# New order of the engines' steps ahead of the experts, fewer filler products, and another place for an expert's weights

### What is the reference?

```python
h = tokens(x)                                   # 6x6 patches of 16x16x3 -> 192, + position, class token: 37 rows
h = h + attention0(layernorm(h))                # 12 heads of 64, causal softmax, biases
h = h + bitlinear_ffn(layernorm(h))             # 192 -> 2x512 -> 192, rows rounded to integers, ternary weights
h = h + attention1(layernorm(h))                # 12 heads of 16, rotary, erf(scores)+1 in place of softmax
y = h + attention2(layernorm(h, ln1_g, ln1_b))  # inner x of the last block, which starts from h
def moe(x):                                     # x = layernorm(y, ln2_g, ln2_b)
    topk_w, idx = top_k(x @ Wrouter, 2)         # of 8 experts
    we = scatter(softmax(topk_w))
    return sum(we[:, e] * (gelu(x @ W1[e]) @ W2[e]) for e in range(8))
return h + y + moe(x)                           # h: output of the third step
```

### Which lines change?

The four lists are written anew. The fillers become 25 tokens with 26 products (58 records in all). On GpSimd all of `low2` comes ahead of `hx` and the last `rstd6`. On VectorE the four `low6` come after the last `y6`; on TensorE the four `logits` come after the last `turn6`. The residual products (`resid`) leave the list and run after piece 4 of the experts. Slot 2 of the expert weights lies at the end of SBUF, clear of the attentions' tiles of layers 1 and 2, so that `high2` waits for the end of attention 0 and no more for the scores of attention 2; `high3` takes that wait. `turn6` transposes overlapping columns as the other layers do, and the copy `dup6` falls away. The norms' arithmetic stays.

```diff
+SBUF_END = 229344
+SLOT = 4 * (4 * FF + 2 * FM * D)
...
     "tensor": """
-        qk0.0 turn1.23 scores0.0 val0.01 turn0.0 scores0.1 qk0.1 turn0.1 quant.0 keep_turn0_0.1 val0.23 weight0.0
-        scores0.2 weight0.1 scores0.3 oturn0.0 oproj0.0 turn0.2 oturn0.1 weight0.2 oproj0.1 oturn0.2 turn0.3 oproj0.2
-        rturn.0 weight0.3 rturn.1 up.0 keep_oproj0_1.2 oturn0.3 up.1 keep_oturn0_2.9 oproj0.3 keep_oturn0_2.4 hturn.0
-        rturn.2 keep_oproj0_2.3 down.0 up.2 keep_up_1.3 hturn.1 keep_up_1.4 down.1 rturn.3 keep_oproj0_3.2 up.3
-        keep_hturn_0.8 turn3.01 proj1.0 hturn.23 keep_up_2.1 down.23 scores1.01 turn3.2 keep_hturn_3.1 turn3.3
-        keep_down_2.5 weight1.0 proj1.1 oturn1.0 weight1.1 scores1.2 oturn1.1 oproj1.0 scores1.3 oproj1.1 weight1.2
-        keep_oturn1_0.5 weight1.3 oturn1.2 keep_oturn1_0.2 turn5.0 oproj1.2 turn5.1 keep_oturn1_0.2 oturn1.3 proj2.0
-        oproj1.3 keep_oturn1_1.1 scores2.0 turn5.2 scores2.1 keep_oturn1_2.6 turn5.3 turn2.0 proj2.1 weight2.0 turn2.1
-        scores2.23 weight2.1 oturn2.0 turn2.2 oturn2.1 oproj2.0 weight2.2 turn2.3 oproj2.1 weight2.3
-        keep_oturn2_0.2 turn6.0 oturn2.2 oproj2.2 oturn2.3 keep_oturn2_1.3 turn6.1 logits.0 oproj2.3 keep_oturn2_2.2 logits.1 turn6.2
-        resid.01 logits.2 turn6.3 keep_oturn2_3.1 resid.2 logits.3 resid.3
+        qk0.0 turn1.2 turn1.3 scores0.0 val0.0 val0.1 scores0.1 turn0.0 qk0.1 turn0.1 quant.0 val0.2 weight0.0 val0.3
+        scores0.2 weight0.1 oturn0.0 scores0.3 turn0.2 oproj0.0 oturn0.1 weight0.2 oproj0.1 oturn0.2 turn0.3 oproj0.2
+        rturn.0 weight0.3 up.0 keep_oproj0_2.1 rturn.1 up.1 oturn0.3 keep_oproj0_2.1 oproj0.3 rturn.2 keep_oproj0_3.1
+        keep_oproj0_2.1 keep_up_0.1 up.2 hturn.0 keep_oproj0_3.1 keep_up_0.1 keep_up_1.1 down.0 hturn.1 down.1
+        keep_down_0.1 rturn.3 keep_down_1.1 up.3 keep_hturn_0.1 turn3.0 turn3.1 proj1.0 hturn.2 hturn.3 down.2 down.3
+        scores1.0 scores1.1 turn3.2 turn3.3 weight1.0 proj1.1 oturn1.0 weight1.1 oproj1.0 scores1.2 oturn1.1 scores1.3
+        oproj1.1 weight1.2 keep_scores1_3.1 weight1.3 oturn1.2 keep_oturn1_1.1 oproj1.2 keep_oproj1_0.1 oturn1.3
+        keep_weight1_3.1 turn5.0 turn5.1 oproj1.3 proj2.0 keep_oproj1_3.1 turn5.2 scores2.0 turn5.3 scores2.1 proj2.1
+        turn2.0 turn2.1 scores2.2 weight2.0 scores2.3 turn2.2 oturn2.0 weight2.1 weight2.2 oturn2.1 oproj2.0 turn2.3
+        oproj2.1 oturn2.2 weight2.3 oproj2.2 turn6.0 oturn2.3 keep_oproj2_2.1 oproj2.3 keep_oproj2_3.1 keep_oturn2_1.1
+        keep_oproj2_2.1 keep_oturn2_2.1 turn6.1 keep_oturn2_1.1 turn6.2 keep_oturn2_3.2 turn6.3 logits.0 logits.1
+        logits.2 logits.3 keep_turn6_2.1 keep_logits_1.1
     """,
     "vector": """
-        qk0_out.0 masks.0 softmax0.0 val0_out.01 softmax0.1 qk0_out.1 mean.0 val0_out.2 ternary.0 val0_out.3 norm0.01
-        softmax0.23 res0.0 rows.0 norm0.2 scale1.0 res0.1 rows.1 scale1.1 int1.0 res0.2 int1.1 rows.2 norm0.3 rparts.0
-        scale1.2 gated.0 root2.0 gated.1 scale2.0 root2.1 int2.0 int1.2 res0.3 scale2.1 rows.3 int2.1 scale1.3 gated.2
-        int1.3 res_f.01 root2.2 y3.01 gated.3 scale2.2 root2.3 scale2.3 int2.23 proj1_out.0 res_f.23 y3.23 weigh1.0
-        norm1.0 weigh1.1 proj1_out.1 norm1.1 res1.0 weigh1.2 res1.1 x1.0 weigh1.3 x1.1 norm1.2 y5.01 norm1.3 res1.2 x1.2
-        y5.2 res1.3 x1.3 softmax2.0 y5.3 softmax2.1 norm2.0 softmax2.2 norm2.1 softmax2.3 res2.0 norm2.2 res2.1 y6.0 norm2.3
-        y6.1 low6.0 res2.2 y6.2 low6.1 res2.3 low6.2 y6.3 low6.3
+        masks.0 qk0_out.0 softmax0.0 val0_out.0 val0_out.1 softmax0.1 qk0_out.1 mean.0 val0_out.2 ternary.0 norm0.0
+        val0_out.3 softmax0.2 norm0.1 softmax0.3 res0.0 rows.0 norm0.2 scale1.0 res0.1 rows.1 scale1.1 int1.0 int1.1
+        res0.2 rows.2 norm0.3 scale1.2 gated.0 root2.0 gated.1 root2.1 int1.2 scale2.0 res0.3 scale2.1 int2.0 rows.3
+        int2.1 scale1.3 res_f.0 int1.3 res_f.1 gated.2 y3.0 y3.1 root2.2 gated.3 scale2.2 root2.3 scale2.3 int2.2
+        int2.3 proj1_out.0 res_f.2 res_f.3 y3.2 y3.3 weigh1.0 weigh1.1 norm1.0 proj1_out.1 norm1.1 res1.0 x1.0
+        weigh1.2 res1.1 weigh1.3 y5.0 norm1.2 x1.1 norm1.3 y5.1 res1.2 x1.2 res1.3 y5.2 x1.3 y5.3 softmax2.0
+        softmax2.1 softmax2.2 norm2.0 softmax2.3 norm2.1 norm2.2 res2.0 res2.1 y6.0 norm2.3 rparts.0 res2.2 y6.1
+        res2.3 y6.2 y6.3 low6.0 low6.1 low6.2 low6.3
     """,
...
-        turn2_out.1 exp2.2 high2.0 oturn2_out.0 turn2_out.2 high2.1 exp2.3 oturn2_out.1 high2.2 turn2_out.3 high2.3 dup6.0
-        oturn2_out.2 high6.0 dup6.1 oturn2_out.3 high6.1 logits_out.0 gelu_set.0 dup6.2 logits_out.1 high6.2 dup6.3
-        logits_out.2 high6.3 logits_out.3
...
+        exp2.0 exp2.1 proj2_out.1 turn2_out.0 exp2.2 turn2_out.1 turn2_out.2 rready.0 oturn2_out.0 exp2.3 oturn2_out.1
+        turn2_out.3 oturn2_out.2 oturn2_out.3 high6.0 high6.1 high6.2 high6.3 logits_out.0 logits_out.1 logits_out.2
+        logits_out.3 gelu_set.0
     """,
     "gpsimd": """
-        bias.0 low0.01 bias.1 low0.2 root1.012 low0.3 root2.01 root1.3 root2.2 rstd3.01 root2.3 keys1.0 rstd3.23 low1.0
-        keys1.1 low1.1 rstd4.01 rstd5.01 rstd4.2 low1.2 rstd5.2 rstd4.3 rstd5.3 low1.3 clear.0 low2.0 low2.1 hx.0 rstd6.0 rstd6.1
-        hx.1 rstd6.2 hx.2 rstd6.3 hx.3 low2.2 low2.3 second.0
+        bias.0 low0.0 root1.0 bias.1 root1.1 root1.2 root2.0 root2.1 low0.1 root1.3 rstd3.0 rstd3.1 root2.2 low0.2
+        root2.3 keys1.0 rstd3.2 rstd3.3 keys1.1 low0.3 low1.0 rstd4.0 rstd5.0 rstd4.1 rstd5.1 rstd4.2 rstd5.2 rstd4.3
+        rstd5.3 clear.0 low1.1 low1.2 low1.3 low2.0 low2.1 low2.2 low2.3 hx.0 rstd6.0 rstd6.1 hx.1 hx.2 rstd6.2 hx.3
+        rstd6.3 second.0
     """,
 }
 
...
         fix = [16512]
         h = put(fix, "h", [R, T, D], F32)
         x1 = put(fix, "x1", [R, T, D], F32)
-        y = put(fix, "y", [R, T, 2 * K0], F32)
+        y = put(fix, "y", [R, T, D], F32)
 
...
-        OT1 = put(r, "OT1", [128, T, 2, R], F32)
+        slot2_at = SBUF_END - SLOT
+        assert r[0] <= slot2_at
...
 
         r = [ffn_at]
         slots.append(expert_slot(1, r))
+        OT1 = put(r, "OT1", [128, T, 2, R], F32)
...
+        slots.append(expert_slot(2, [slot2_at]))
         r = [work_at]
-        slots.append(expert_slot(2, r))
         slots.append(expert_slot(3, r))
...
                 for c in range(2):
-                    a = c * (K0 if L == L6 else K1)
-                    if L == L6 and c == 1:
-                        pe.wait_ge(RT["dup"], i + 1)
-                    tr = nc.tensor.transpose(ps[:, 2 * i, c * R:(c + 1) * R], y[:, i, a:a + 128], ident[0:R, 0:R])
+                    tr = nc.tensor.transpose(ps[:, 2 * i, c * R:(c + 1) * R], y[:, i, K1 * c:K1 * c + 128], ident[0:R, 0:R])
...
@@ -823,6 +829,8 @@
                     up(j)
                 if j == 4:
                     shares_turned()
+                    for i in range(T):
+                        residual_turned(i)
                 if j == 6:
...
                         act.wait_ge(F["res"], T)
                     elif e == 2:
+                        act.wait_ge(A0["op"], T)
+                    elif e == 3:
                         act.wait_ge(A2["s"], T)
                     elif e >= SLOTS:
...
-            def last_columns_again(i):
-                act.wait_ge(*after(L6, "y", i))
-                nc.scalar.copy(y[:, i, D:2 * K0], y[:, i, K0:D]).then_inc(RT["dup"], 1)
-
...
@@ -1322,7 +1328,7 @@
                 dve.wait_ge(*after(L6, "xt", i))
                 nc.vector.tensor_tensor(xT[:, 0, cols(i)], ps[:, 2 * i, 0:R], xT[:, 1, cols(i)].bitcast(F32), ALU.subtract
                                         ).then_inc(RT["lo"], 1)
-                nc.vector.tensor_tensor(xT[K1:128, 2, cols(i)], ps[K1:128, 2 * i, R:2 * R],
+                nc.vector.tensor_tensor(xT[0:K1, 2, cols(i)], ps[K1:128, 2 * i, R:2 * R],
                                         xT[K1:128, 2, cols(i)].bitcast(F32), ALU.subtract).then_inc(RT["lo"], 1)
```

More of the change, by code:

```diff
@@ L77 @@
+        softmax2.1 softmax2.2 norm2.0 softmax2.3 norm2.1 norm2.2 res2.0 res2.1 y6.0 norm2.3 rparts.0 res2.2 y6.1
+        res2.3 y6.2 y6.3 low6.0 low6.1 low6.2 low6.3
     """,
     "scalar": """
-        qk0_out.0 turn1_out.23 exp0.0 magnitude.0 turn0_out.0 exp0.1 qk0_out.1 magic.0 rready.0 turn0_out.1 high0.012
-        oturn0_out.0 high0.3 exp0.2 turn0_out.2 exp0.3 oturn0_out.12 turn0_out.3 round1.01 rturn_out.01 gate_act.0
-        round1.2 gate_act.1 gated.0 oturn0_out.3 round2.0 gated.1 rturn_out.2 hturn_out.0 round2.1 gate_act.2 round1.3
@@ L82 @@
-        hturn_out.1 gated.2 rturn_out.3 gate_act.3 turn3_out.01 gated.3 round2.23 hturn_out.23 proj1_out.0 erf1.0
-        turn3_out.2 high1.01 turn3_out.3 erf1.1 high1.23 oturn1_out.0 proj1_out.1 erf1.2 oturn1_out.1 erf1.3
-        oturn1_out.2 turn5_out.01 oturn1_out.3 proj2_out.0 turn5_out.2 exp2.0 turn5_out.3 turn2_out.0 exp2.1 proj2_out.1
-        turn2_out.1 exp2.2 high2.0 oturn2_out.0 turn2_out.2 high2.1 exp2.3 oturn2_out.1 high2.2 turn2_out.3 high2.3 dup6.0
```

(19 more changed lines are left out.)

### What did one profiled run look like?

How to read it: one execution, slowest core, us unless ns; L and a number is a source line. 1 busy time by engine, 2 the same in 40 slices (tenths; PEclk the granted TensorE clock), 3 DMA queues, 4 the chain that set the end, 5 groups by cost and what they waited for, 6 DMA issues and landing times.

```text
span 234.4 us, 4849 instructions; the slowest of 8 cores (231.4 to 234.4 us)
## 1 busy us (share of the span) xinstructions
PE 220.3 (94%) x1852; PEld 201.4 (86%) x1852; DVE 159.2 (68%) x371; ACT 124.7 (53%) x271; POOL 100.5 (43%) x135
## 2 busy tenths in 40 slices
PE   8969899998999999999999999949999999999993
PEld 8759569587979897998999998839999999999993
DVE  0044544489789988556968147785299999996782
ACT  2001373946465645613155739421598798786662
POOL 8536100045233324343454108462069999993000
PEclk9999999999999999999999999975899999999999
DMA  6999889910006000000000600005100652500001
GB/s 133 204 260 278 181 217 276 379 46 1 4 1 238 0 0 4 0 0 3 0 3 0 238 0 3 0 1 184 55 0 3 235 201 59 213 3 3 0 0 39
DMA packets 6718, 20.30 MB, mean 87 GB/s; under 512 B 1343, under 2 KB 3151, under 8 KB 6376
## 3 DMA queue, kind: packets, MB, share of 16 engines
q1 hardware_dynamic: 5880, 18.58, 25.5%
q0 software_dynamic: 384, 0.84, 2.4%
q10 hardware_dynamic: 432, 0.59, 1.0%
HBM read 19.78 MB, written 0.23 MB: 85 GB/s over the span
## 4 chain that ended last, share of the span: by engine, by line
PE 78%; DVE 8%; DMA 5%; ACT 4%; issue 2%; POOL 1%; ACTq 0%; DVEq 0%; POOLq 0%
PE ps L785 15%; PE ps L507 6%; PE ps L508 6%; DMA wtok<-in_wtok_dram 5%; PE ps L653 5%; PE ps L746 4%; PE ps L598 3%; PE ps L511 3%; PE ps L512 3%; PE ps L794 3%; PE ps L795 3%; PE ps L801 3%; PE ps L799 3%; PE ps L800 3%; PE ps L690 3%; PE ps L582 2%
## 5 line engine op out<-in xcount | busy, mean ns | idle before, releaser
L439 POOL TENSOR_TENSOR e1l<-est,e1h 128x768 fp32r<-128x768 f32 x16 | 30.5, 1922 | 41.4 <-ACT e1h L953 41.3
L1401 DVE TENSOR_TENSOR gl<-graw,gh 128x296 fp32r<-128x296 f32 x48 | 38.1, 793 | 5.3 <-ACT gh L1042 5.0
L785 PE MATMUL ps<-xT,e1h 128*128 128x296 f32 x144 | 36.0, 314 | 0.0
L785 PE MATMUL ps<-xT,e1l 128*128 128x296 f32 x96 | 28.7, 311 | 0.0
L1042 ACT CAST gh<-graw 128x296 fp32r<-128x296 f32 x48 | 21.0, 438 | 10.4 <-DVE graw L1394 5.5
L785 PEld LDWEIGHTS ps<-xT,e1h 128*128 128x128 f32 x144 | 26.3, 201 | 0.0
L1036 ACT ACTIVATE graw<-ps 128x296 f32<-128x296 f32 x48 | 19.9, 415 | 7.4 <-PE ps L785 7.2
L507 PE MATMUL ps<-xf,w 128*128 128x148 f32 x108 | 22.9, 294 | 0.7 <-ACT xf L840 0.7
L1394 DVE TENSOR_TENSOR graw<-graw,ps 128x296 f32<-128x296 f32 x48 | 21.6, 452 | 2.6 <-PE ps L811 2.6
L508 PE MATMUL ps<-xf,w 128*128 128x148 f32 x108 | 22.4, 289 | 0.0
L746 PE MATMUL ps<-ones 128*128 128x128 f32 x134 | 19.5, 284 | 0.0
(11 more groups left out here) (201 smaller groups left out, 527.2 us busy)
## 6 DMA issues: line engine op xcount, KB each, us to landing
est<-in_moe_dram SPq DMA_DIRECT2D x8, 768.0 KB, 5.6
est<-in_moe_dram SPq DMA_DIRECT2D x8, 576.0 KB, 6.7
w<-in_w_dram SPq DMA_DIRECT2D x1, 1152.0 KB, 11.2
win_in<-in_win_dram SPq DMA_DIRECT2D x1, 1024.0 KB, 10.6
w<-in_w_dram SPq DMA_DIRECT2D x5, 192.0 KB, 9.4
xp<-in_x_dram SPq DMA_DIRECT2D x3, 296.0 KB, 7.1
wtok<-in_wtok_dram ACTq DMA_DIRECT2D x3, 192.0 KB, 5.9
wo<-in_wo_dram SPq DMA_DIRECT2D x1, 576.0 KB, 18.7
```

What stands on the lines that cost most here:

```text
L439: nc.gpsimd.tensor_tensor(e1l[:, c, :], raw, e1h[:, c, :].bitcast(F32), ALU.subtract).then_inc(W["el"], 1)
L785: mm = nc.tensor.matmul(ps[:, 2 + j % 4, 0:N], wt, xT[:, k, :], start=(n == 0), stop=(n == 4))
L1401: nc.vector.tensor_tensor(gl[:, j % 3, :], graw[:, j % RING, :], gh[:, j % 3, :].bitcast(F32), ALU.subtract).then_inc(X["gl"], 1)
```

### How long did it take before?

| | us |
|---|---|
| measured, median of 3 | 235.82 |
| profiled execution, slowest core's span | 234.4 (its own time 236.24) |
| spans of the 8 cores | 231.4 to 234.4 |
| TensorE matmul busy | 220.3 (94%) |
| VectorE busy | 159.2 (68%) |
| ScalarE busy | 124.7 (53%) |
| GpSimd busy | 100.5 (43%) |
| granted clock of the slowest core, whole span | 0.978 |

### What did the forecast say?

TensorE was taken to bound the experts, and a chain of small VectorE steps around 155 us. With the clock kept, -2.2 + 0 + 1.1 - 3.1 + 0.7 - 1.5 = -5.0 us; likeliest 231.3 us, between 227.0 and 236.0.

### What happened to the run time?

Change in run time: -1.5%.

The changed kernel takes 232.12 us (median of five executions, the lowest 231.74) against 235.82 us for the kernel before: the ratio is 0.9847 with a 95% interval of 0.9812 to 0.9881. One of the five, 247.32 us, was disturbed and is left out of the ratio. The time lies 0.8 us above the forecast of 231.3 us. The trace counts 52 filler records for the 26 filler products (two each), not the 58 of the description, so 82 records went and not 76.

A forecast was written before the change was run, and what follows sets the result against it.

The forecast's parts named there:

- two cases: At the last norm: clock kept sums to -5.0 us, held a little likelier; clock lost at the same place, -2.6 us.
- The stretched norm: Last tile's norm on VectorE: taking GpSimd's pieces out of that place takes 2.2 us off the path.
- The clock kept at the last norm: First expert products: TensorE no longer idles long enough to lose its clock; with the slow stretch, 3.1 us come off.
- Residual products: Eight leave the stretch ahead of the experts, 1.9 us; they return as sixteen at full clock, about 2.1 us: net nothing.
- The selection wanted sooner: In the experts with the clock kept: the selection chain is wanted sooner and TensorE waits some 0.7 us for it.
- The low columns behind the last norm: Ahead of the experts: VectorE's low columns queue behind the last norm, giving 1.1 us back.
- Fillers and the new order: TensorE's lists: 76 of 134 filler records go, 11 us, nearly all filling waits; with the new order, 1.5 us gained.
- The rival, a clock lost in the feed-forward stage: At 60 to 95 us: two idle stretches of 7 us at half clock cost 7 us, 238 us; chance of slower 0.17.

### Why was the prediction right, and where it was not?

The measured time, 232.12 us, is inside the forecast 227.0 to 236.0 us and 3.7 us under the 235.82 us of before, where 4.5 were forecast. The main cause of the gain in the slowest core's time is that GpSimd's last two pieces of expert 2's low parts no longer run beside the last layer norm on VectorE. Put back there in the changed kernel (with the one GpSimd step `hx.3` that had also stood there), they bring the time to 235.46 us; moved away alone, in the kernel before, they bring it to 233.85 us where the kernel before, run beside it, took 236.29 us. The second part is the new order ahead of the last residual sum: it is worth 1.8 us on the slowest cores and 3.1 us in the mean of the eight. That the total came within 0.8 us of the forecast is in part luck. The forecast had two cases, 230.8 us with the clock kept at the last norm and 233.2 us with it lost. The clock was lost there on six of eight cores, and a larger gain of the new order than forecast made up for much of it.

**The stretched norm, 2.2 us: right.** The forecast took this much off the path for two VectorE steps of the last norm that GpSimd's pieces no longer hold up. The two steps took 1.54 and 1.58 us before and take 0.41 and 0.42 us after; with the pieces moved alone the norm ended 2.69 us after the last residual in place of 4.78, so 2.1 us sooner. The page "SBUF — State Buffer" of the Trainium skill, section "SBUF: two separate sides", says that a VectorE operation with two inputs in SBUF and a GpSimd operation that reads SBUF use a shared pair of ports, which the one that starts first holds for its whole instruction while the other waits. The traces agree in which steps stretch: steps with two SBUF inputs stretched beside GpSimd's pieces (1.54, 1.58, 1.62 and 2.67 us where 0.4 is usual), steps with one input in PSUM kept their 0.22 and 0.24 us beside them.

**The clock kept at the last norm, 3.1 us: wrong on most cores.** The forecast held it a little likelier that TensorE, no longer idle for long at the last norm, would keep its full clock. The idling did go: on every core the wait of 2.70 us there went, and the longest wait left behind the last output product is 0.49 us. The clock fell all the same. Only two cores of the profiled execution held 1.00; the others fell to 0.50 between the last norm and the first expert products or within these, core 1 after TensorE had been busy for 4.53 of 5 us, at full clock (stretch, length, busy us of TensorE, its weight loads, VectorE, ScalarE, GpSimd, then granted clock, DMA share, GB/s):

```profile
150.00:155.00 5.00, 4.53 (x41) 3.93 (x42) 3.94 (x15) 1.33 (x6) 1.83 (x4) 1.00 0.03 9
```

With only GpSimd's pieces moved in the kernel before, no wait there was longer than 0.73 us, and all eight cores fell. So one long wait is not the only way to lose the clock; what else decides it is not shown. From the first expert product to the first down product the time is 9.42 us with the clock kept, 10.15 to 10.69 us with it lost. In the kernel before it was 8.6 to 10.0 us, with half clock but without the residual products. So this stretch became longer (8.96 to 10.69 us on core 1), and the clock gave nothing back on the slowest core.

**Residual products, net nothing: right in size.** The forecast took 1.9 us off ahead of the experts and put 2.1 us back among them. Sixteen records at full clock take 1.95 us among the expert products (core 6); ahead of the experts two groups of four had taken 0.97 and 1.11 us. No run moved them alone.

**The selection wanted sooner, 0.7 us: mis-sized.** The forecast let TensorE wait this long for the router's selection if it kept its clock. On a core with full clock (core 6) TensorE was idle 0.1 us ahead of the turn of the shares.

**The low columns behind the last norm, 1.1 us back: mis-sized.** The forecast charged this for forming all low columns on VectorE behind the last norm. From the norm's end to the end of the low columns it is 2.01 us after and 1.57 us before, so 0.4 us. What the forecast left out is the other side: in the kernel before, the last residual sum stood behind another tile's norm and low columns on VectorE, and began 1.15 us after its product's end (core 1 of the kernel before, TensorE's and VectorE's timeline):

```profile
148.78 0.85 PE L668 MATMUL ps<-proj,OT 128*74 128x192 f32 x4
...
150.78 0.35 DVE L1309 TENSOR_TENSOR x<-ps,x 74x192 f32<-74x192 f32 x1
```

In the changed kernel it begins 0.08 us after it (core 6).

**Fillers and the new order, 1.5 us: the term that was far off, and in both directions.** The forecast gave 1.5 us for the fillers taken out (it counted 76 records, 82 went) and the new order together. With the clock at 1.00 the new lists bring the last residual to 133.84 us after the first embedding sum in place of 138.77: 4.9 us. The first half of the third attention's projections begins 0.2 us earlier, the second half 3.0 us, the last residual 4.9 us; so 2.8 us are won between the halves and 1.9 us behind the second. Which steps are needed for the 2.8 us is left open: two attempts to carry over a few of them to the kernel before gave 239.59 and 239.94 us. Fillers alone explain little of it: with 30 of the 67 products taken out of the kernel before, its time did not move (235.56 us, a ratio of 1.0001) and its last residual came 0.5 us sooner.

**The rival, a clock lost in the feed-forward stage: it came, at a smaller price.** As the way to a slower kernel the forecast named waits of the feed-forward stage in which the clock falls, two stretches of 7 us at half clock that cost 7 us. Six of eight cores fell once or twice between 70 and 105 us. One fall cost 1.3, 1.7 and 2.5 us on three cores, two falls 3.2 us on the three others, so that the six reached the last residual at 135.2 to 137.0 us after the first embedding sum in place of 133.8. With 17 filler products put back into that stretch all eight cores kept the clock there and arrived at 133.9 us, and the kernel took 229.3 us. The change thus left 2.8 us on the table by taking fillers from an order that needed them. The page "TensorE: Matmul & The Clock Gate" of the Trainium skill, "What's actually happening", says that the clock follows how busy TensorE has been of late. The traces agree: with the 17 products back, nine of them inside one wait of 2.60 us, the granted clock of 70 to 80 us was 1.00 on every core, where core 1 had had 0.89 and 0.77.

The sum for a core that lost its clock twice, core 1 of both profiled executions: 1.8 us won up to the last residual (4.9 at full clock, 3.2 lost through the clock), 2.5 us from there to the experts, 1.7 us lost from there to the first down product, 0.15 lost behind it; that is 2.4 us. The slowest cores of the two executions differ by more, 234.4 to 229.9 us, mostly because the slowest core before had its first embedding sum at 14.35 us, 2.3 us later than core 1 (the cores spread over 11.7 to 14.4 us there in both executions).

### What carries over to other kernels?

When an engine off the path stretches the steps of one on the path, look at what it does under the last chain of small steps ahead of a TensorE stage, and move that work, before touching the chain: moving one token of GpSimd's list was worth 2.4 us here. A filler is judged by the wait it fills: 30 of them could go from an order whose longest wait was then 1.58 us at no cost in the time, while an order with a wait of 2.60 us took 232.1 us without and 229.3 us with 17 products, nine of them in that wait. After a reordering, list the granted clock for every core and in windows of 5 us, since the slowest core's mean (0.978 before and after) hid that the falls had moved to another stage.

### What was not expected of the hardware?

- The same program, with the same times to 0.02 us up to the feed-forward stage (60.08 to 60.10 us from the first embedding sum to tile 3's first residual on all cores), kept the clock on two cores and lost it once or twice on six between 70 and 105 us; in another execution of it the mean clocks by core were different again (1.000 on cores 3 and 6, 0.978 on 1 and 2). The page "TensorE: Matmul & The Clock Gate" of the Trainium skill, "What's actually happening", says that the hardware's look at TensorE's activity runs free of the kernel's start; the trace agrees in that equal work fell or did not fall by core, but no run here tries that cause by itself.
- VectorE's step can stand through several GpSimd instructions in a row and not only one: 2.67 us for a step of 0.41, while GpSimd's own pieces stayed at 0.58 and 0.99 us.
